# A token mixer's residual: from an addition on VectorE to identity matmuls on TensorE

## The chip, the cores and the metric

One Trainium2 chip, one of its cores. The metric is the device time of one execution in microseconds, median of the runs. The engines are TensorE (PE; its weight loads are listed as PEld), VectorE (DVE), ScalarE (ACT), GpSimd (POOL) and SyncE (SP), which issues most transfers. Engines wait for one another by semaphores.

## What is computed

The whole kernel is a small language model tower: a token mixer of four layers, attention, routed experts. The change is in the token mixer:

```python
B, T, D, INNER, N, L = (2, 2048, 256, 512, 64, 4)

def _layer(x, W_in_l, cw, cb, WB, WC, Dv, Wo, g, b):
    xp = x @ W_in_l.T
    x_in, x_gate = jnp.split(xp, 2, axis=-1)
    ...  # causal convolution of 4 taps over x_in, channel by channel
    u = _silu(jnp.transpose(xc, (0, 2, 1)))
    Bu = u @ WB.T
    ...  # h = 0.95 * h + 0.05 * Bu over the tokens
    y = hs @ WC.T + Dv * u
    y = y * _silu(x_gate)
    y = y @ Wo.T
    z = y + x
    mu = jnp.mean(z, axis=-1, keepdims=True)
    var = jnp.var(z, axis=-1, keepdims=True)
    return (z - mu) * jax.lax.rsqrt(var + 1e-05) * g + b

x = tok_emb[tokens] + pos_emb[jnp.arange(tokens.shape[1])][None]
for l in range(L):
    x = _layer(x, ...)
```

The line of interest is `z = y + x`, the residual.

## The kernel before

The mixer works in units of one layer, one batch row and one block of 512 tokens: 4 x 2 x 4 = 32 units, in the order of the list `PLACES`. Blocks of a batch row must follow one another within a layer, and a layer's block follows the same block of the layer before; two blocks are interleaved, so that the input of the next unit is usually ready long before (`turns_early`). In four units (1, 2, 29, 30) it is only ready late (`turns_late`).

The order of work on each engine is written out by hand, in the program's order of `unit(u)` of that engine:

- TensorE: `project(u, "inner")` (24 matmuls, L621 to L623: weights and input split into a high and a low part of type fp32r), `turn(u + 1)` (L609, transposes of the next input by the identity), `project_out(u - 1)` (L653), `project_b(u)` (L630, the projection to the state, which waits for u chunk by chunk), `project(u, "gate")` (24 more), `project_c(u)` (L639, L640).
- VectorE: `convolve(u)` (L470, 12 operations), `split_inputs(u + 1)` (L525), `row_stats(u - 1)` (L501 the residual addition into `z`, L505 to L513 statistics), `recur` (L480, the scan), `split_state` (L486), `add_skip` (L536), sometimes `split_weights` (L519) and `embed` (L458).
- ScalarE: copies out of the banks (L402, L350), `take_inputs` (x_whole and x_hi with the norm's gain and shift by column), silu (L412), and, ahead of the last gate copy, `normalise(u - 1)` (L387), which writes `z_hat`.
- GpSimd: `scale_of(u - 1)` (L297, L299), the product of y and gate (L324), `norm_rows(u - 1)` (L310, L314).

The input of a layer exists twice. As columns (`x_hi`, `x_lo`, channels on the partitions) it feeds the projections. As rows (`resid`, tokens on the partitions) it is kept for the residual: GpSimd's `norm_rows` applies gain and shift to `z_hat` again, row by row, and `resid` has one buffer for each of four chains (two batch rows, two interleaved blocks). Embeddings are gathered by GpSimd into `resid` (L271), 16 transfers ahead of the first unit for the first two blocks of each batch row; GpSimd then waits for `norm_rows_in` (g_row and b_row of all four layers) and scales `w_b` (L292), which TensorE's first `project_b` waits for. The projections out go to two PSUM banks, `ring_d`, each for two tiles of 128 tokens; a bank is free again when VectorE has added it into `z`.

Of the kernel before, what the change touches and what calls it, by code (L numbers as in the profile page):

```python
# [5 lines left out]
P = 128  # L6
# [25 lines left out]
def build_token_mixer(nc, d, h_out, used):  # L32
# [25 lines left out]
    CHAINS = STREAMS * B  # L58
# [41 lines left out]
    with ExitStack() as ctx:  # L100
# [13 lines left out]
        x_hi = [sb(f"tm_x_hi{b}", [P, KC, BLK], F32R) for b in range(B)]  # L114
        x_lo = [sb(f"tm_x_lo{b}", [P, KC, BLK], F32R) for b in range(B)]
# [11 lines left out]
        g_row = sb("tm_g_row", [P, L, D])  # L127
        b_row = sb("tm_b_row", [P, L, D])
        ident = sb("tm_ident", [P, P])
        decay = sb("tm_decay", [P, 1])  # L130
# [3 lines left out]
        resid = [sb(f"tm_resid{b}", [P, TB, D]) for b in range(CHAINS)]  # L134
# [6 lines left out]
        z = sb("tm_z", [P, TB, D])  # L141
# [25 lines left out]
        ident_zero = sem("tm_ident_zero")  # L167
        gather_begun = sem("tm_gather_begun")
        aggregation_begun = sem("tm_aggregation_begun")
        emb_in = [sem(f"tm_emb_in{q}") for q in range(CHAINS)]  # L170
# [8 lines left out]
        d_drained = event("tm_d_drained")  # L179
# [36 lines left out]
        def _(sp):  # L216
# [31 lines left out]
            sp.dma_start(g_row[:], d["ln_g"].partition_broadcast(P)).then_inc(norm_rows_in, 16)  # L248
            sp.dma_start(b_row[:], d["ln_b"].partition_broadcast(P)).then_inc(norm_rows_in, 16)
# [14 lines left out]
        def _(pool):  # L264
# [22 lines left out]
            for b in range(B):  # L287
                gather(UNIT_OF[0, b, 1])
# [12 lines left out]
            def norm_rows(u):  # L301
                l, b, blk = PLACES[u]
                rows = resid[chain(u)] if l < L - 1 else done[b]
                if l == L - 1:
                    pool.wait_ge(stored[b].sem, stored[b].at(16 * blk))
                else:
                    pool.wait_ge(d_drained.sem, d_drained.at((u + 1) * D_PER))
                for t in range(TB):
                    pool.wait_ge(z_hat_ready.sem, z_hat_ready.at(u * TB + t + 1))
                    pool.tensor_tensor(rows[:, t, :], z_hat[u % 2][:, t, :], g_row[:, l, :],  # L310
                                       ALU.mult).then_inc(scaled.sem, 1)
                for t in range(TB):
                    pool.wait_ge(scaled.sem, scaled.at(u * TB + t + 1))
                    pool.tensor_tensor(rows[:, t, :], rows[:, t, :], b_row[:, l, :],  # L314
                                       ALU.add).then_inc(rows_ready.sem, 1)

            for u in range(UNITS):
# [20 lines left out]
        def _(act):  # L338
# [2048 lines left out]
```

## Time and profile before

| | us |
|---|---|
| median of 3 runs | 3459.49 |
| lowest, highest | 3457.32, 3460.97 |
| the profiled execution | 3457.91 |
| its span, first to last instruction | 3456.2 |

| engine | busy us | share of the span |
|---|---|---|
| TensorE matmul | 3061.2 | 89% |
| TensorE weight load | 2208.1 | 64% |
| VectorE | 2573.6 | 74% |
| ScalarE | 1991.1 | 58% |
| GpSimd | 2125.5 | 61% |

The token mixer takes the first 900 us of the span; attention has most of the rest. The profile's matmuls are pipelined: the end of one is modelled and lies over the start of the next, so distances between starts tell the pace better than durations. A fp32 matmul of the mixer is two passes in the trace. The mean granted clock of TensorE was 0.963 of its full 2.4 GHz.

### The profile page before, as it was taken

The page shows a single profiled execution, that of the slowest core. Times are in us where ns is not written, and L with a number is a line of the kernel's source. Part 1 is how long each engine was busy: PE and PEld are TensorE (multiplying, and loading weights), DVE is VectorE, ACT ScalarE, POOL GpSimd, SP SyncE. Part 2 cuts the span into 40 slices and gives each one's busy share as a digit, 9 for nine tenths or more (in the row PEclk, how much of TensorE's full clock was granted, in tenths as well). Part 3 has the DMA queues.
Part 4 walks back from the last instruction along what each step waited for, and adds up shares of the span by engine and source line. Part 5 has one row for each costly group of instructions (what it writes and reads, how often), then busy time and mean ns, then how long its engine had stood idle before and what let it go on. Part 6 is the DMA issues. An engine that isn't in the chain of part 4 may idle for free. (4 is left out here: it accounts for less than half of the span.)

```text
span 3456.2 us, 58570 instructions
## 1 busy us (share of the span) xinstructions
PE 3061.2 (89%) x14262; PEld 2208.1 (64%) x14262; DVE 2573.6 (74%) x4834; ACT 1991.1 (58%) x3783; POOL 2125.5 (61%) x2649
## 2 busy tenths in 40 slices
PE   6999999998689999999999999999999999688297
PEld 4676777776356666666666666666666666466186
DVE  5888888887587787777777778778777777465654
ACT  4555555555356666667667666666666766300164
POOL 3565667565347777776777777777777777500154
PEclk9999999999889999999999999999999999899599
DMA  4000100000200000000000000000000000342244
GB/s 135 7 13 1 31 1 25 1 1 13 66 4 11 12 11 14 9 10 13 9 12 13 9 12 11 9 12 13 9 11 11 11 9 10 105 140 105 60 120 92
DMA packets 70833, 100.28 MB, mean 29 GB/s; under 512 B 16224, under 2 KB 48224, under 8 KB 70240
## 3 DMA queue, kind: packets, MB, share of 16 engines
q1 hardware_dynamic: 52320, 74.24, 7.2%
q0 software_dynamic: 7680, 12.72, 1.9%
q10 hardware_dynamic: 10496, 9.51, 0.8%
q8 instruction: 128, 2.10, 0.3%
q14 instruction: 209, 1.71, 0.2%
HBM read 62.50 MB, written 33.95 MB: 28 GB/s over the span
## 5 line engine op out<-in xcount | busy, mean ns | idle before, releaser
L1234 ACT ACTIVATE at_e<-at_ps_s 128x512 f32<-128x512 f32 (+3 forms) x1280 | 672.0, 530 | 409.2 <-PE at_ps_s L1340 387.5
L1128 POOL TENSOR_TENSOR at_e_lo<-at_e,at_e_hi 128x512 fp32r<-128x512 f32 x512 | 690.9, 1356 | 257.0 <-ACT at_e_hi L1238 204.1
L1304 DVE TENSOR_REDUCE at_part_max<-at_ps_max 128x1 f32<-128x512 f32 x768 | 520.0, 685 | 142.3 <-PE at_ps_max L1412 136.8
L1412 PE MATMUL at_ps_max<-at_k_hh,at_q_hl 128*128 128x512 f32 (+3 forms) x1280 | 502.6, 409 | 69.8 <-DVE at_k_lo L1285 38.3
L1319 DVE TENSOR_TENSOR at_e_lo<-at_e,at_e_hi 128x512 fp32r<-128x512 f32 (+3 forms) x768 | 511.5, 667 | 70.8 <-POOL at_e_hi L1145 67.4
L1145 POOL TENSOR_SCALAR at_e_hi<-at_e 128x512 fp32r<-128x512 f32 (+3 forms) x768 | 474.5, 618 | 145.3 <-POOL at_e L1141 97.3
L1339 PE MATMUL at_ps_s<-at_q_hl,at_k_hh 128*128 128x512 f32 (+3 forms) x1280 | 478.8, 374 | 41.3 <-ACT at_e_hi L1238 21.6
L1351 PE MATMUL at_ps_o<-at_e_hi,at_v_lo 128*66 128x512 f32 (+3 forms) x1280 | 473.5, 370 | 0.5 <-POOL at_e_hi L1145 0.5
L1354 PE MATMUL at_ps_o<-at_e_lo,at_v_hi 128*66 128x512 f32 (+3 forms) x1280 | 464.1, 363 | 9.9 <-DVE at_e_lo L1319 8.7
L1340 PE MATMUL at_ps_s<-at_q_hm,at_k_lo 128*128 128x512 f32 (+3 forms) x1280 | 469.5, 367 | 0.0
L1352 PE MATMUL at_ps_o<-at_e_hi,at_v_hi 128*66 128x512 f32 (+3 forms) x1280 | 461.4, 360 | 0.0
L470 DVE SCALAR_TENSOR_TENSOR tm_u<-tm_xin,tm_conv_w,tm_u 128x512 f32<-128x512 f32 x384 | 392.9, 1043 | 58.0 <-ACT tm_xin L350 48.9
L1412 PEld LDWEIGHTS at_ps_max<-at_k_hh,at_q_hl 128*128 128x128 f32 x1280 | 241.7, 191 | 172.5 <-issue 78.8
L1339 PEld LDWEIGHTS at_ps_s<-at_q_hl,at_k_hh 128*128 128x128 f32 x1280 | 242.7, 190 | 153.7 <-ACT at_e_hi L1238 35.0
L1300 DVE CUSTOM_DVE_ANT_0 at_ps_max<-at_ps_max,at_mask_qk 128x128 f32<-128x128 f32 (+3 forms) x512 | 252.9, 494 | 100.2 <-PE at_ps_max L1412 92.5
L1238 ACT ACTIVATE at_e_hi<-at_ps_s 128x512 fp32r<-128x512 f32 x512 | 303.7, 593 | 0.0
L1340 PEld LDWEIGHTS at_ps_s<-at_q_hm,at_k_lo 128*128 128x128 f32 x1280 | 242.8, 190 | 37.8
L324 POOL TENSOR_TENSOR tm_u<-tm_u,tm_gate 128x512 f32<-128x512 f32 x128 | 174.0, 1392 | 125.4 <-DVE tm_u L536 125.4
L1354 PEld LDWEIGHTS at_ps_o<-at_e_lo,at_v_hi 128*66 128x66 f32 x1280 | 175.7, 137 | 108.4 <-DVE at_e_lo L1319 19.6
L1141 POOL TENSOR_SCALAR_AFFINE_SELECT at_e<-at_e 128x128 f32<-128x128 f32 x512 | 184.5, 360 | 95.7 <-ACT at_e L1234 48.8
L1352 PEld LDWEIGHTS at_ps_o<-at_e_hi,at_v_hi 128*66 128x66 f32 x1280 | 175.7, 137 | 92.7 <-issue 9.3
L653 PE MATMUL tm_ring_d<-tm_w_out,tm_u 128*128 128x256 f32 x1024 | 227.2, 379 | 1.6 <-POOL tm_u L324 1.5
(248 smaller groups left out, 5918.9 us busy)
## 6 DMA issues: line engine op xcount, KB each, us to landing
attention_t<-at_o_sb SPq DMA_DIRECT2D x128, 128.0 KB
ro_o_slab<-attention_t SPq DMA_DIRECT2D x8, 2048.0 KB, 11.1
ex_w_up<-in_w_up SPq DMA_DIRECT2D x8, 768.0 KB, 4.2
ex_w_dn<-in_w_dn SPq DMA_DIRECT2D x8, 768.0 KB, 5.8
tm_done<-in_w_in SPq DMA_DIRECT2D x8, 512.0 KB, 4.8
h_mixed<-tm_done SPq DMA_DIRECT2D x8, 512.0 KB, 2.8
la_rows<-h_mixed SPq DMA_DIRECT2D x8, 512.0 KB, 4.6
ro_rows<-h_mixed SPq DMA_DIRECT2D x8, 512.0 KB, 5.2
```

What stands on the lines that cost most here:

```text
L470: dve.scalar_tensor_tensor(out=acc, in0=xin[:, c, j:j + BLK], scalar=conv_w[:, l, c, j:j + 1], in1=acc, op0=ALU.mult, op1=ALU.add).then_in ...
L1128: pool.tensor_tensor(e_lo[sn % E_RING][:, off:], e[sn % E_RING][:, off:], e_hi[sn % E_RING][:, off:].bitcast(F32), ALU.subtract).then_inc( ...
L1145: pool.tensor_scalar(e_hi[sn % E_RING][:, off:], e[sn % E_RING][:, off:], 1.0, 1.0, ALU.mult, ALU.mult).then_inc(e_rounded_pool.sem, 1)
L1234: act.activation(e[sn % E_RING][:, off:], ps_s[sn % S_RING][:, off:], ACT.Exp, scale=SCALE).then_inc(e_ready.sem, 1)
L1304: dve.tensor_reduce(part_max[:, i, u:u + 1], ps_max[n % MAX_RING][:, 0:w], AX.X, ALU.max).then_inc(max_read.sem, 1)
L1319: dve.tensor_tensor(e_lo[sn % E_RING][:, off:], e[sn % E_RING][:, off:], e_hi[sn % E_RING][:, off:].bitcast(F32), ALU.subtract).then_inc(e ...
L1339: pe.matmul(out[:, off:], k_hh[h][:, keys], q_hl[h][:, queries], start=True, stop=False)
L1340: pe.matmul(out[:, off:], k_lo[h][:, keys], q_hm[h][:, queries], start=False, stop=True).then_inc(s_full.sem, 1)
L1351: pe.matmul(out[:, off:], v_lo[b][:, kc, h, :], e_hi[i][:, off:], start=(kc == 0), stop=False)
L1352: pe.matmul(out[:, off:], v_hi[b][:, kc, h, :], e_hi[i][:, off:], start=False, stop=False)
L1354: pe.matmul(out[:, off:], v_hi[b][:, kc, h, :], e_lo[i][:, off:], start=False, stop=(s in ENDS)).then_inc(pv_done.sem, 1)
L1412: pe.matmul(ps_max[n % MAX_RING][:, 0:w], q_hl[hn][:, i * P:(i + 1) * P], k_hh[hn][:, u * QB:u * QB + w], start=True, stop=True).then_inc( ...
```

## The change

The rows for the residual go. `project_out` keeps the bank open after the four matmuls of a tile and adds x to it by four more: for each half k of the 256 channels the 128x128 block of x_hi, then of x_lo, is the stationary operand and a rounded identity `ident_r` the moving one, so that the block is transposed and added. x_hi and x_lo therefore live one unit longer and have three buffers where they had two. `row_stats` reads the bank, and so does `normalise`; a bank is free when `z_hat` is written. `z`, `resid` and `d_drained` are gone, `norm_rows` runs for the last layer only, g_row and b_row hold only that layer. Embeddings go to one buffer for each batch row, and the gather of a block follows the turn of the block before.

```diff
-        x_hi = [sb(f"tm_x_hi{b}", [P, KC, BLK], F32R) for b in range(B)]
-        x_lo = [sb(f"tm_x_lo{b}", [P, KC, BLK], F32R) for b in range(B)]
+        x_hi = [sb(f"tm_x_hi{i}", [P, KC, BLK], F32R) for i in range(X_RING)]
+        x_lo = [sb(f"tm_x_lo{i}", [P, KC, BLK], F32R) for i in range(X_RING)]
...
-            sp.dma_start(g_row[:], d["ln_g"].partition_broadcast(P)).then_inc(norm_rows_in, 16)
-            sp.dma_start(b_row[:], d["ln_b"].partition_broadcast(P)).then_inc(norm_rows_in, 16)
+            sp.dma_start(g_row[:], d["ln_g"][L - 1].partition_broadcast(P)).then_inc(norm_rows_in, 16)
+            sp.dma_start(b_row[:], d["ln_b"][L - 1].partition_broadcast(P)).then_inc(norm_rows_in, 16)
...
             pool.wait_ge(set_up, 3)
-            for b in range(B):
-                gather(UNIT_OF[0, b, 1])
             pool.wait_ge(norm_rows_in, 32)
...
-                if u >= 1:
+                if u - 1 in LAST_LAYER:
                     norm_rows(u - 1)
                 for b in range(B):
-                    for blk in range(STREAMS, BLOCKS):
-                        if u == UNIT_OF[L - 1, b, blk - STREAMS] + 1:
-
-                            pool.wait_ge(d_drained.sem, d_drained.at(u * D_PER))
-                            gather(UNIT_OF[0, b, blk])
+                    for blk in range(1, BLOCKS):
+                        old, new = UNIT_OF[0, b, blk - 1], UNIT_OF[0, b, blk]
+                        if u == max(old, 0):
+
+                            pool.wait_ge(a_full.sem, a_full.at(fill_no["turn", old, KC - 1] + 1))
+                            gather(new)
...
             def normalise(u):
 
-                act.wait_ge(rows_ready.sem, rows_ready.at((u - 1) * TB))
-                if u >= 2 and PLACES[u - 2][0] < L - 1:
+                if u - 2 in LAST_LAYER:
+                    act.wait_ge(scaled.sem, scaled.at((LAST_LAYER.index(u - 2) + 1) * TB))
+                elif u >= 2:
...
-                    act.activation(z_hat[u % 2][:, t, :], z[:, t, :], ACT.Identity, scale=rstd[:, t:t + 1],
+                    act.activation(z_hat[u % 2][:, t, :], ring_d[t // 2][:, t % 2, :], ACT.Identity, scale=rstd[:, t:t + 1],
                                    bias=shift[:, t:t + 1]).then_inc(z_hat_ready.sem, 1)
...
+            act.wait_ge(set_up, 3)
             round_weights(0)
             take_inputs(0)
+            act.activation(ident_r[:], ident[:], ACT.Copy).then_inc(ident_rounded, 1)
...
             def row_stats(u):
-                w = source(u)
+                for t in range(TB):
+                    dve.wait_ge(d_full.sem, d_full.at(u * D_PER + t // 2 + 1))
+                    dve.bn_stats(stats[:, t, :], ring_d[t // 2][:, t % 2, :]).then_inc(stat_step.sem, 1)
+                m = u * STAT_PER
                 dve.wait_ge(z_hat_ready.sem, z_hat_ready.at(u * TB))
-                for i in range(D_PER):
-                    n = u * D_PER + i
-                    dve.wait_ge(d_full.sem, d_full.at(n + 1))
...
-                    dve.tensor_tensor(z[:, 2 * i:2 * i + 2, :], ring_d[n % D_RING][:],
-                                      resid[chain(u)][:, 2 * i:2 * i + 2, :], ALU.add).then_inc(d_drained.sem, 1)
-                for t in range(TB):
-                    dve.wait_ge(d_drained.sem, d_drained.at(u * D_PER + t // 2 + 1))
-                    dve.bn_stats(stats[:, t, :], z[:, t, :]).then_inc(stat_step.sem, 1)
...
             def project_out(u):
                 l, y = PLACES[u][0], act_u[u % 2]
+                x_parts = [x[u % X_RING][:, k, :] for k in range(KC) for x in (x_hi, x_lo)]
                 for i in range(D_PER):
-                    n = u * D_PER + i
-
-                    pe.wait_ge(d_drained.sem, d_drained.at(n - D_RING + 1))
+
+                    pe.wait_ge(z_hat_ready.sem, z_hat_ready.at((u - 1) * TB + 2 * i + 2))
                     for j in range(2):
                         t = 2 * i + j
+                        ts = slice(t * P, (t + 1) * P)
                         for c in range(IC):
                             pe.wait_ge(y_ready.sem, y_ready.at(u * IC + c + 1))
-                            mm = pe.matmul(ring_d[n % D_RING][:, j, :], y[:, c, t * P:(t + 1) * P],
-                                           w_out[:, l, c, :], start=(c == 0), stop=(c == IC - 1))
+                            pe.matmul(ring_d[i][:, j, :], y[:, c, ts], w_out[:, l, c, :], start=(c == 0), stop=False)
+                        for n, x in enumerate(x_parts):
+                            ks = slice(n // 2 * P, (n // 2 + 1) * P)
+                            mm = pe.matmul(ring_d[i][:, j, ks], x[:, ts], ident_r[:], start=False,
+                                           stop=(n == len(x_parts) - 1))
                     mm.then_inc(d_full.sem, 1)
```

On TensorE, between the turn and the projection to the state, a unit had this before (`tm_ring_d` the banks of the projection out, `tm_u` the gated y and u, `tm_ring_c` the state's bank):

```order
L609 MATMUL tm_ring_a<-tm_ident,tm_resid 128x128 x8
L653 MATMUL tm_ring_d<-tm_w_out,tm_u 128x256 x16
L630 MATMUL tm_ring_c<-tm_u,tm_w_b 128x512 x4
L621 MATMUL tm_ring_a<-tm_x_hi,tm_w_in_hi 128x512
L622 MATMUL tm_ring_a<-tm_x_lo,tm_w_in_hi 128x512
```

Now the last of the four token tiles and what follows it reads like this (L637 stands for L653 of before, L613 for L630, L604 for L621, L640 is new):

```order
L637 MATMUL tm_ring_d<-tm_w_out,tm_u 128x256 x4
L640 MATMUL tm_ring_d<-tm_ident_r,tm_x_hi 128x128
L640 MATMUL tm_ring_d<-tm_ident_r,tm_x_lo 128x128
L640 MATMUL tm_ring_d<-tm_ident_r,tm_x_hi 128x128
L640 MATMUL tm_ring_d<-tm_ident_r,tm_x_lo 128x128
L613 MATMUL tm_ring_c<-tm_u,tm_w_b 128x512 x4
L604 MATMUL tm_ring_a<-tm_x_hi,tm_w_in_hi 128x512
L605 MATMUL tm_ring_a<-tm_x_lo,tm_w_in_hi 128x512
```

The group of L637 and its four L640 stands four times in a unit, all of it ahead of the projection to the state.

On GpSimd, from the end of its set-up into unit 2, before:

```order
L271 DMA tm_resid<-in_tok_emb,tm_ids 128x256 x16
L292 TENSOR_SCALAR tm_w_b<-tm_w_b 128x512 x4
L324 TENSOR_TENSOR tm_u<-tm_u,tm_gate 128x512 x4
L297 TENSOR_TENSOR tm_rstd<-tm_var_eps,tm_minus_half 128x4
L299 TENSOR_TENSOR tm_shift<-tm_minus_mean,tm_rstd 128x4
L324 TENSOR_TENSOR tm_u<-tm_u,tm_gate 128x512 x4
L310 TENSOR_TENSOR tm_resid<-tm_z_hat,tm_g_row 128x256 x4
L314 TENSOR_TENSOR tm_resid<-tm_resid,tm_b_row 128x256 x4
```

and now:

```order
L268 DMA tm_emb<-in_tok_emb,tm_ids 128x256 x8
L287 TENSOR_SCALAR tm_w_b<-tm_w_b 128x512 x4
L314 TENSOR_TENSOR tm_u<-tm_u,tm_gate 128x512 x4
L268 DMA tm_emb<-in_tok_emb,tm_ids 128x256 x4
L292 TENSOR_TENSOR tm_rstd<-tm_var_eps,tm_minus_half 128x4
L294 TENSOR_TENSOR tm_shift<-tm_minus_mean,tm_rstd 128x4
L314 TENSOR_TENSOR tm_u<-tm_u,tm_gate 128x512 x4
L268 DMA tm_emb<-in_tok_emb,tm_ids 128x256 x4
```

Eight of the gathers have moved behind the scaling of w_b (L287) and the products of units 0 and 1 (L314), and the two row operations of a unit are gone here.

## Rows read from the trace of the kernel before

**Rows 1.** Timeline, TensorE, unit 24: start us, us, engine line op out<-in xcount [idle].
```profile
672.11 1.04 PE L609 MATMUL tm_ring_a<-tm_ident,tm_z_hat 128*128 128x128 f32 x8
672.98 7.07 PE L653 MATMUL tm_ring_d<-tm_w_out,tm_u 128*128 128x256 f32 x32
679.89 2.74 PE L630 MATMUL tm_ring_c<-tm_u,tm_w_b 128*128 128x512 f32 x6
683.21 1.13 PE L630 MATMUL tm_ring_c<-tm_u,tm_w_b 128*128 128x512 f32 x2 [0.58 <-ACT tm_u L412]
...
689.65 0.45 PE L639 MATMUL tm_ring_c<-tm_hs_split,tm_w_c_hi 128*128 128x512 f32 x1
```
**Rows 2.** Waits, TensorE, 60 to 890 us: waiter, awaited, total us, times, longest.
```profile
PE tm_ring_c L630 <- ACT tm_u L412: 25.3, 30, 1.6
PE tm_ring_c L639 <- DVE tm_u L536: 11.6, 31, 0.4
```
**Rows 3.** Timeline, VectorE: convolutions of units 1, 5, 24, then unit 24's scan and split.
```profile
60.09 9.03 DVE L470 SCALAR_TENSOR_TENSOR tm_u<-tm_xin,tm_conv_w,tm_u 128x512 f32<-128x512 f32 x12
...
175.00 11.86 DVE L470 SCALAR_TENSOR_TENSOR tm_u<-tm_xin,tm_conv_w,tm_u 128x512 f32<-128x512 f32 x12
...
669.54 12.86 DVE L470 SCALAR_TENSOR_TENSOR tm_u<-tm_xin,tm_conv_w,tm_u 128x512 f32<-128x512 f32 x12 [1.96 <-ACT tm_xin L350]
...
686.82 1.27 DVE L480 TENSOR_TENSOR_SCAN tm_xin<-tm_decay,tm_state_tail,tm_ring_c 128x512 f32<-128x512 f32 x1
688.86 0.69 DVE L486 TENSOR_TENSOR tm_hs_split<-tm_xin,tm_hs_split 64x512 fp32r<-64x512 f32 x1 [0.76 <-ACT tm_hs_split L427]
```
**Rows 4.** Timeline, TensorE's weight loads in attention, fp32r operands.
```profile
1051.99 0.19 PEld L1340 LDWEIGHTS at_ps_s<-at_q_hm,at_k_lo 128*128 128x128 f32 x1
1052.10 0.19 PEld L1412 LDWEIGHTS at_ps_max<-at_k_hh,at_q_hl 128*128 128x128 f32 x1
1052.21 0.14 PEld L1351 LDWEIGHTS at_ps_o<-at_e_hi,at_v_lo 128*66 128x66 f32 x1
```
**Rows 5.** Timeline, TensorE in attention, matmuls with 66 columns to load.
```profile
1348.61 0.40 PE L1423 MATMUL at_ps_m<-at_ident_r,at_minus_max 128*66 128x128 f32 x4
1348.86 0.44 PE L1412 MATMUL at_ps_max<-at_k_hh,at_q_hl 128*128 128x512 f32 x1
```
**Rows 6.** Timeline, TensorE, unit 5.
```profile
185.44 1.12 PE L630 MATMUL tm_ring_c<-tm_u,tm_w_b 128*128 128x512 f32 x2 [1.58 <-ACT tm_u L412]
187.68 1.13 PE L630 MATMUL tm_ring_c<-tm_u,tm_w_b 128*128 128x512 f32 x2 [1.11 <-ACT tm_u L412]
```
**Rows 7.** Timeline, GpSimd, unit 24.
```profile
670.43 4.64 POOL L310 TENSOR_TENSOR tm_resid<-tm_z_hat,tm_g_row 128x256 f32<-128x256 f32 x4
675.03 4.58 POOL L314 TENSOR_TENSOR tm_resid<-tm_resid,tm_b_row 128x256 f32<-128x256 f32 x4
```
**Rows 8.** Timeline, the end of the mixer.
```profile
891.84 0.69 DVE L501 TENSOR_TENSOR tm_z<-tm_ring_d,tm_resid 128x512 f32<-128x512 f32 x1 [2.71 <-PE tm_ring_d L653]
892.45 1.40 DVE L505 BATCH_NORM_STATS2 tm_stats<-tm_z 128x6 f32<-128x256 f32 x4
...
894.73 1.02 POOL L297 TENSOR_TENSOR tm_rstd<-tm_var_eps,tm_minus_half 128x4 f32<-128x4 f32 x1 [3.34 <-DVE tm_minus_mean L513]
```
**Rows 9.** The head: timeline, and DMA issues (KB each, us to landing).
```profile
22.46 0.43 SPq L248 DMA_DIRECT2D tm_g_row<-in_ln_g  x1
22.93 0.43 SPq L249 DMA_DIRECT2D tm_b_row<-in_ln_b  x1
...
tm_g_row<-in_ln_g SPq DMA_DIRECT2D x1, 512.0 KB, 13.6
tm_b_row<-in_ln_b SPq DMA_DIRECT2D x1, 512.0 KB, 14.3
...
37.37 2.71 POOL L292 TENSOR_SCALAR tm_w_b<-tm_w_b 128x512 f32<-128x512 f32 x4 [11.67 <-DMA tm_b_row<-in_ln_b]
...
40.13 6.11 PE L630 MATMUL tm_ring_c<-tm_u,tm_w_b 128*128 128x512 f32 x8 [14.74 <-POOL tm_w_b L292]
```

More of the change, by code:

```diff
@@ L126, in build_token_mixer @@
         b_col = sb("tm_b_col", [P, L, KC])
-        g_row = sb("tm_g_row", [P, L, D])
-        b_row = sb("tm_b_row", [P, L, D])
+        g_row = sb("tm_g_row", [P, D])
+        b_row = sb("tm_b_row", [P, D])
         ident = sb("tm_ident", [P, P])
+        ident_r = sb("tm_ident_r", [P, P], F32R)
         decay = sb("tm_decay", [P, 1])
@@ L133, in build_token_mixer @@
         pos = sb("tm_pos", [P, TB, D])
-        resid = [sb(f"tm_resid{b}", [P, TB, D]) for b in range(CHAINS)]
+        emb = [sb(f"tm_emb{b}", [P, TB, D]) for b in range(B)]
         done = [sb(f"tm_done{b}", [P, TB, D]) for b in range(B)]
@@ L167, in build_token_mixer @@
         ident_zero = sem("tm_ident_zero")
+        ident_rounded = sem("tm_ident_rounded")
         gather_begun = sem("tm_gather_begun")
         aggregation_begun = sem("tm_aggregation_begun")
-        emb_in = [sem(f"tm_emb_in{q}") for q in range(CHAINS)]
+        emb_in = [sem(f"tm_emb_in{b}") for b in range(B)]
         emb_step = sem("tm_emb_step")
@@ L301, in norm_rows @@
             def norm_rows(u):
[L302 to L307, printed above, removed]
+                _, b, blk = PLACES[u]
+                n, rows = LAST_LAYER.index(u) * TB, done[b]
+                pool.wait_ge(stored[b].sem, stored[b].at(16 * blk))
                 for t in range(TB):
                     pool.wait_ge(z_hat_ready.sem, z_hat_ready.at(u * TB + t + 1))
-                    pool.tensor_tensor(rows[:, t, :], z_hat[u % 2][:, t, :], g_row[:, l, :],
-                                       ALU.mult).then_inc(scaled.sem, 1)
+                    pool.tensor_tensor(rows[:, t, :], z_hat[u % 2][:, t, :], g_row[:], ALU.mult).then_inc(scaled.sem, 1)
                 for t in range(TB):
-                    pool.wait_ge(scaled.sem, scaled.at(u * TB + t + 1))
-                    pool.tensor_tensor(rows[:, t, :], rows[:, t, :], b_row[:, l, :],
-                                       ALU.add).then_inc(rows_ready.sem, 1)
+                    pool.wait_ge(scaled.sem, scaled.at(n + t + 1))
+                    pool.tensor_tensor(rows[:, t, :], rows[:, t, :], b_row[:], ALU.add).then_inc(rows_ready.sem, 1)
             for u in range(UNITS):
@@ L367, in take_inputs @@
                     act.wait_ge(a_full.sem, a_full.at(n + 1))
-                    bank, x = ring_a[n % A_RING][:], x_hi[t % 2]
+                    bank, x = ring_a[n % A_RING][:], x_hi[t % X_RING]
                     if source(t) is None:
@@ L444, in _ @@
         def _(dve):
-            for ev in (emb_added, c_drained, d_drained, conv_step, state_kept,
+            for ev in (emb_added, c_drained, conv_step, state_kept,
                        stat_step, x_split,
@@ L521, in split_inputs @@
             def split_inputs(t):
-                x, lo = x_hi[t % 2], x_lo[t % 2]
+                x, lo = x_hi[t % X_RING], x_lo[t % X_RING]
                 for k in range(KC):
@@ L601, in turn @@
                     pe.wait_ge(emb_added.sem, emb_added.at(blk * B + b + 1))
-                    rows = resid[chain(t)]
+                    rows = emb[b]
                 else:
@@ L612, in project @@
             def project(u, what, chunks):
-                l, x, lo_x = PLACES[u][0], x_hi[u % 2], x_lo[u % 2]
+                l, x, lo_x = PLACES[u][0], x_hi[u % X_RING], x_lo[u % X_RING]
                 pe.wait_ge(a_drained.sem, a_drained.at(fill_no["turn", u, KC - 1] + 1))
```

25 lines of the change are left out of this document (8 added, 17 removed).

## The prediction

> **What bounds the kernel now.** Only the token mixer is touched, so I read one of its units closely and then count units. First the timeline of TensorE in unit 24 of 32 [rows 1]: projections out of unit 23 from 672.98 to 679.89 (32 passes, 0.216 us each), six passes of the projection to the state, a gap, two more passes from 683.21, the gate projections up to 689.65, then the four output chunks of the state. The reader is to see that TensorE stands still in two places only. Then the waits of TensorE over the stage [rows 2]: 25.3 us in 30 waits of L630 for ScalarE's silu (ACT tm_u), which itself follows the last convolution on VectorE [rows 3], and 11.6 us in 31 waits of L639 for L536, an exchange over a ring of two banks that the change doesn't touch. So a unit is TensorE's own work plus one wait for VectorE's convolution. Both engines are nearly full, and the change takes from the one and gives to the other. The wait of 25.3 us is all that more TensorE work could use up.
>
> The printed idle is a little too small. A pass of L630 is spaced 0.43 us (six in 2.74, of which the last is shown as 0.59 long), and the two after the gap span 1.13 = 0.43 + 0.59 + 0.11. So of the true gap 0.59 - 0.43 = 0.16 us is hidden by the modelled end and 0.11 by the early start: 0.58 printed is 0.85 real [rows 1]. Over 30 waits that is 25.3 + 30 x 0.27 = 33.4 us.
>
> **TensorE, added.** Each projection out gets 16 matmuls of 128 stationary columns and 128 moving ones (four token tiles, two halves, x_hi and x_lo), in type fp32r, standing before the projection to the state. Their cost is set by what is slower, streaming 128 columns or loading 128 weight columns. Three weight loads of this type stand 0.11 us apart where the matmuls between them have 128 columns [rows 4]. The eight transposes of unit 24, the same shape though not the same type, take 0.87 us to the next line's start, 0.109 each [rows 1]. Where only 66 columns are loaded, four matmuls with 128 moving columns take 0.25 us, 0.0625 each [rows 5]. So the load decides, and I take 0.109: 16 x 0.109 = 1.75 us a unit. The ends are 0.0625 (the load costs nothing, 1.0 us a unit; less isn't possible, as work is only added) and 0.17 (load and streaming one after the other, 0.109 + 0.0625, 2.7 us a unit); these loads and transposes are of the same shape [rows 1, 4], so I stay with the middle.
>
> The Trainium skill, TensorE: Matmul & The Clock Gate, section Back-to-back issue gap, states about 81 ns for a sustained load and matmul of 128 columns; by it the 16 would cost 1.30 us, and the sum would end near 3462.
>
> **What that does to the wait.** In unit 24 the third pair of L630 would start at 679.89 + 1.75 and the last pair at 682.46 + 1.75 = 684.2, while its operand came at 683.3. The wait of 0.85 is gone even if VectorE gained nothing. Waits run to 1.6 us for a single one [rows 2], below 1.75 too. Only units 5 and 9 wait longer in sum: in unit 5 1.58 and 1.11 us as printed [rows 6], 3.2 us real, since VectorE starts the convolution late, after splitting weights; there the convolution has to get shorter as well. It does: the 12 operations took 9.03 us where GpSimd was idle, 11.86 and 12.86 us where it worked [rows 3], and the work is norm_rows, 4.64 + 4.58 us a unit [rows 7], which stays in the last layer's 8 units alone. So all 33.4 us go. VectorE saves 3 us of convolution and 1.3 us of additions a unit, and it buys nothing beyond this: TensorE has no wait left that it could shorten. The sum over 31 projections out: 31 x 1.75 = 54.3 added, less 33.4, +20.9 us. In the four units that turn the next input late, ScalarE's normalise comes after the third gate copy, so the chain through it shifts by the same amount, and the sum holds there.
>
> **Covers.** Statistics read the bank: 1.40 us for four from SBUF now, 0.69 for a 512-element read of a bank [rows 8], so between 0.35 and 0.69 each. The last two can start only when TensorE ends the second bank. From there TensorE has 3.4 us of L630 (8 x 0.43) and 5.5 of gate work (from 684.2 to 689.65) before it needs hs_split [rows 1]; after L630 VectorE and ScalarE need the scan to L486's end, 689.55 - 686.82 = 2.7 us [rows 3]. So 5.5 - 2.7 = 2.8 of slack, and the new reads cost nothing; without it they would cost at most 1.4 us a unit. The scaling of ScalarE reads the bank now: no wait follows before the next turn. The bank is held until z_hat is written, in the gate phase, and the inner projections and the turn stand between that and the next projection out; so the new wait of TensorE on z_hat_ready, behind which L630 is queued, is over before TensorE comes to it. The ring of three x buffers keeps the input of the unit before and that of the next apart; no wait. Rounding the identity is one 128x128 copy on an idle ScalarE. Gathers move on GpSimd to units 0, 1 and the first layer's later units, after the y products; nothing is due there before scale_of, which waits for VectorE's statistics much later, as norm_rows and its 9.2 us ahead of it did.
>
> **The head.** TensorE's first L630 waits 14.74 us for GpSimd's scaling of w_b, which started at 37.37 when b_row had landed [rows 9]. g_row landed at 22.46 + 13.6 = 36.06 and b_row at 22.93 + 14.3 = 37.23, so 512 KB take 1.17 us at that full DMA load. The two now carry a quarter: 2 x 0.88 = 1.8 us less. Eight gathers of 128 KB are no longer in front: 1 MB, at that rate 2.3 us, more for their small rows. Bounds: 0 (the w_b transfers of small packets set the pace) and 5.6; the queue is in order up to b_row, so I take 4.5 us less.
>
> **The tail.** After the last projection out nothing hides: +1.75, less the second addition (892.45 - 891.84 = 0.6) and two of four statistics (0.7) that are done before [rows 8]: +0.4.
>
> **Sum.** The profiled execution took 3457.9 us, 1.6 below the median. 3457.9 + 20.9 + 0.4 - 4.5 = 3474.7, and on the scale of the median 3476.
>
> **Rivals.**
> Cheap loads, on the other side: if weight loads of fp32r hide wholly, 0.0625 each, a unit gets 1.0 us. 31.0 - 33.4 = -2.4, tail 1.0 - 1.3 = -0.3, head -4.5: 3457.9 - 7.2 + 1.6 = 3452, faster. It decides at 0.075 us per matmul (31 x 16 x 0.075 = 37 = 33.4 + the head's gain less the tail). Against it stand the loads 0.11 apart [rows 4]. Chance 0.06.
> Half-hidden loads, half way between the two prices, 0.086 each: a unit gets 1.37, 42.5 - 33.4 = +9.1, tail 0, head -4.5: 3457.9 + 4.6 + 1.6 = 3464, no difference. For it: the trace has no run of 16 loads of exactly this kind. Against it: the loads 0.11 apart [rows 4]. The skill's figure leads to the same side. Chance 0.10.
> Loads that do not overlap, 0.17 each: 31 x 2.7 = 83.7 - 33.4 = +50.3, tail +1.4, head -4.5: 3507. Against: the transposes. Chance 0.06.
> The relief doesn't come, VectorE's convolution being slow for another reason: units 5 and 9 keep 3.2 - 1.75 = 1.5 us each, +3. The head brings nothing: +4.5. Both in the forecast's range.
> That the change doesn't do what it says is excluded by the order of instructions.
>
> **How the numbers follow.** Forecast 3476, chance 0.70, own range 3466 to 3486. Cheap loads 0.06, half-hidden 0.10, not overlapped 0.06, something unseen 0.08 (split between both sides). The range of 8 in 10 takes in the forecast and the half-hidden case: 3459 to 3488. About 0.2% (7 us) is what a measurement of this kernel can tell from no change. Faster: 0.06 + 0.01. Same, 3453 to 3466: 0.10 + 0.04. Slower: the rest, 0.79.
>
> **What would show it.** TensorE: 512 new matmuls 0.109 us apart; L630's successor without a wait for ScalarE outside the head; a usual unit 0.9 us longer. VectorE: convolutions of 9 to 10 us, and waits for TensorE in the place of work. Head: the scaling of w_b starting near 33. Wrong would be: L630 still waiting, identity matmuls below 0.08 or above 0.13 us, a new wait of L640's line, or statistics that end after the gate projections.

## The result and the profile after

| | before | changed |
|---|---|---|
| median | 3460.23 us (6 runs, 3457.32 to 3467.70) | 3475.88 us (6 runs, 3467.99 to 3477.61) |
| profiled execution | 3457.91 | 3476.35 |
| its span | 3456.2 | 3474.6 |

The ratio is 1.0040, 95% interval 1.0026 to 1.0054: slower by 0.4%, and 3476 was predicted. The share of busy time shows how little shares say. VectorE and GpSimd lost 110 and 216 us of work, TensorE gained 44 us, and the kernel got slower.

```profile
PE 3104.8 (89%) x14774; PEld 2267.1 (65%) x14774; DVE 2463.7 (71%) x4770; ACT 1987.6 (57%) x3784; POOL 1909.5 (55%) x2457
```

**TensorE, unit 24** (timeline; start us, us, what, idle before). L592 is the turn, L637 the output projection, L640 the new identity matmul, L613 the projection to the state (L609, L653 and L630 in [rows 1]).

```profile
681.67 0.49 PE L592 MATMUL tm_ring_a<-tm_ident,tm_z_hat 128*128 128x128 f32 x3
682.00 1.89 PE L637 MATMUL tm_ring_d<-tm_w_out,tm_u 128*128 128x256 f32 x8
683.54 0.41 PE L640 MATMUL tm_ring_d<-tm_ident_r,tm_x_hi 128*128 128x128 f32 x1
683.79 0.27 PE L640 MATMUL tm_ring_d<-tm_ident_r,tm_x_lo 128*128 128x128 f32 x1
683.90 0.28 PE L640 MATMUL tm_ring_d<-tm_ident_r,tm_x_hi 128*128 128x128 f32 x1
684.01 0.27 PE L640 MATMUL tm_ring_d<-tm_ident_r,tm_x_lo 128*128 128x128 f32 x1
684.12 1.94 PE L637 MATMUL tm_ring_d<-tm_w_out,tm_u 128*128 128x256 f32 x8
...
690.64 3.65 PE L613 MATMUL tm_ring_c<-tm_u,tm_w_b 128*128 128x512 f32 x8
693.73 0.80 PE L604 MATMUL tm_ring_a<-tm_x_hi,tm_w_in_hi 128*128 128x512 f32 x1
...
699.61 0.39 PE L622 MATMUL tm_ring_c<-tm_hs_split,tm_w_c_hi 128*128 128x512 f32 x1
```

Three things are to be seen. The identity matmuls stand 0.11 us apart (the 0.25 after the first is the modelled end of the longer matmul ahead of it). The phase of the projection out takes 690.64 - 682.00 = 8.64 us where it took 679.89 - 672.98 = 6.91 [rows 1], 1.73 more. And the eight passes of L613 stand in one row, 3.09 us to L604 without a gap, where [rows 1] had 6, a gap of 0.58 printed, and 2. The unit as a whole, from its first inner projection to that of the next, went from 25.78 to 26.65 us.

**TensorE's waits**, 60 to 930 us. The row of L630 for ScalarE's silu, 25.3 us in [rows 2], has no successor. L622 for L519 is the exchange of L639 for L536 in [rows 2], as it was.

```profile
PE tm_ring_c L622 <- DVE tm_u L519: 11.5, 31, 0.4
PE tm_ring_a L604 <- issue: 6.7, 3, 2.2
PE tm_ring_a L592 <- ACT tm_z_hat L379: 4.6, 4, 1.2
PE tm_ring_a L604 <- DVE tm_x_lo L508: 2.4, 1, 2.4
```

**VectorE, unit 24** (timeline), beside [rows 3].

```profile
678.58 9.76 DVE L464 SCALAR_TENSOR_TENSOR tm_u<-tm_xin,tm_conv_w,tm_u 128x512 f32<-128x512 f32 x12 [1.97 <-ACT tm_xin L341]
...
689.45 0.76 DVE L487 BATCH_NORM_STATS2 tm_stats<-tm_ring_d 128x6 f32<-128x256 f32 x2
690.85 0.76 DVE L487 BATCH_NORM_STATS2 tm_stats<-tm_ring_d 128x6 f32<-128x256 f32 x2 [0.63 <-PE tm_ring_d L640]
...
694.33 1.28 DVE L474 TENSOR_TENSOR_SCAN tm_xin<-tm_decay,tm_state_tail,tm_ring_c 128x512 f32<-128x512 f32 x1 [1.94 <-PE tm_ring_c L613]
696.93 0.69 DVE L480 TENSOR_TENSOR tm_hs_split<-tm_xin,tm_hs_split 64x512 fp32r<-64x512 f32 x1 [1.32 <-ACT tm_hs_split L419]
```

The convolution fell from 12.86 to 9.76 us, and what VectorE saved it now spends waiting for TensorE: 0.63 us ahead of the second pair of statistics, 1.94 us ahead of the scan. The split of the state ends at 697.6, 2 us before TensorE asks for it at 699.61.

**The head and the end of the mixer** (timelines, beside [rows 9] and [rows 8]).

```profile
33.61 3.43 POOL L287 TENSOR_SCALAR tm_w_b<-tm_w_b 128x512 f32<-128x512 f32 x4 [20.11 <-DMA tm_b_row<-in_ln_b]
37.10 1.22 PE L613 MATMUL tm_ring_c<-tm_u,tm_w_b 128*128 128x512 f32 x1 [9.94 <-POOL tm_w_b L287]
...
910.27 1.02 POOL L292 TENSOR_TENSOR tm_rstd<-tm_var_eps,tm_minus_half 128x4 f32<-128x4 f32 x1 [3.82 <-DVE tm_minus_mean L496]
```

Where the 18.4 us between the two profiled executions stand: the first inner projection of unit 1 began at 50.42 (before 54.25), -3.8; from there to that of unit 31 it takes 18.7 us longer; the rest of the mixer to tm_rstd adds 0.6. So tm_rstd comes 910.27 - 894.73 = 15.5 us later. The span grew by another 2.9 us in attention and routing, whose code is the same. In the traces of the experiments below that stretch took between 0.2 us less and 6.6 us more than before, in no order that follows the edits, so nothing ties it to the change; its cause stays open. Differences of a few us between two traces can lie there alone.

### The profile page after: what moved, and what is told of

Its sections match the earlier page's. It is cut to its first block and busy times, and to the rows that moved or that the text cites. A ratio compares the mean times of both kernels' runs of the same rounds, so it can differ in the third digit from the quotient of the medians.

```text
span 3474.6 us, 59248 instructions
## 1 busy us (share of the span) xinstructions
PE 3104.8 (89%) x14774; PEld 2267.1 (65%) x14774; DVE 2463.7 (71%) x4770; ACT 1987.6 (57%) x3784; POOL 1909.5 (55%) x2457
## 5 line engine op out<-in xcount | busy, mean ns | idle before, releaser
L464 DVE SCALAR_TENSOR_TENSOR tm_u<-tm_xin,tm_conv_w,tm_u 128x512 f32<-128x512 f32 x384 | 319.4, 852 | 61.8 <-ACT tm_xin L341 52.7
L314 POOL TENSOR_TENSOR tm_u<-tm_u,tm_gate 128x512 f32<-128x512 f32 x128 | 174.0, 1392 | 234.2 <-DVE tm_u L519 234.2
L637 PE MATMUL tm_ring_d<-tm_w_out,tm_u 128*128 128x256 f32 x1024 | 247.8, 384 | 1.6 <-POOL tm_u L314 1.5
```

Of the source, the lines that this page charges most:

```text
L464: dve.scalar_tensor_tensor(out=acc, in0=xin[:, c, j:j + BLK], scalar=conv_w[:, l, c, j:j + 1], in1=acc, op0=ALU.mult, op1=ALU.add).then_in ...
```

## The experiments

Times of before in the first four: 3458.7 us (17 runs); in the last four 3458.73 (14 runs). Theory: a TensorE matmul of the identity costs its 0.11 us, always; GpSimd's row work slows VectorE's convolution and thereby makes TensorE wait; the new TensorE work alone would have used up nearly all of these waits. Rivals: the price is in streaming or somewhere else than the 512 matmuls; the waits vanish only thanks to the faster convolution; the convolution is slow for another reason.

**The price, taken away.**

```diff
-                            pe.matmul(ring_d[i][:, j, :], y[:, c, ts], w_out[:, l, c, :], start=(c == 0), stop=False)
-                        for n, x in enumerate(x_parts):
-                            ks = slice(n // 2 * P, (n // 2 + 1) * P)
-                            mm = pe.matmul(ring_d[i][:, j, ks], x[:, ts], ident_r[:], start=False,
-                                           stop=(n == len(x_parts) - 1))
+                            mm = pe.matmul(ring_d[i][:, j, :], y[:, c, ts], w_out[:, l, c, :], start=(c == 0), stop=(c == IC - 1))
```

> The changed kernel without its 512 identity matmuls (left out: the residual, so z = y). Theory (TensorE bounds a unit, each identity matmul costs its weight load of 0.109 us, 1.75 us a unit, and the shorter convolution has removed the wait of the projection to the state): 32 x 1.75 = 56 us less than the changed kernel, of which the 8 units in which GpSimd still writes rows give back a wait of about 0.9 us each, 7 us. So about 3476 - 56 + 7 = 3427 us. Rival (VectorE still bounds the unit, and the extra matmuls only filled a hole): 3460 us or more, and large waits for ScalarE's silu on TensorE.

Measured: 3428.88 us (3426.63 to 3430.62), ratio 0.9916 (0.9901 to 0.9930). The rest of the change, taken alone, is worth 30 us, and the identity matmuls cost 47. Its unit 24 takes 24.88 us, 1.77 less than in the changed kernel: 0.111 for each of 16. The 47 are less than 32 x 1.77 = 57, because waits that these matmuls filled are open again in seven units, 8.3 us in all by the distances of the starts (6.1 as printed). Six of the seven (12, 13, 18, 19, 28, 29) are those in which GpSimd still makes rows for the last layer, and the convolution takes 12.8 to 13.6 us; the seventh is unit 1. Waits of TensorE in this kernel:

```profile
PE tm_ring_c L613 <- ACT tm_u L404: 6.1, 7, 1.4
```

**The price, doubled.**

```diff
-                x_parts = [x[u % X_RING][:, k, :] for k in range(KC) for x in (x_hi, x_lo)]
+                x_parts = [x[u % X_RING][:, k, :] for k in range(KC) for x in (x_hi, x_lo, x_hi, x_lo)]
-                            ks = slice(n // 2 * P, (n // 2 + 1) * P)
+                            ks = slice(n // 4 * P, (n // 4 + 1) * P)
```

> The changed kernel with every identity matmul done twice (the residual is then added twice). Theory: nothing hides them any more, so 512 more at 0.109 us each, +56 us: 3532 us, and together with the kernel that has none a line whose second half is steeper than its first by the 7 us of the first. Rival (half-hidden loads, 0.086): +44 us, 3520. Rival (VectorE or the bank bounds the unit): less than +30 us.

Measured: 3533.80 us (3532.83 to 3535.03), ratio 1.0221 (1.0206 to 1.0236). 57.9 us for 512 more matmuls is 0.113 each; unit 24 takes 28.44 us, 1.79 more. With no wait left in the way, the second 16 cost what the first 16 did.

**Load or stream?** The moving identity is set beside zeros, so that a matmul streams 256 columns for the same 128 loaded.

```diff
-        ident_r = sb("tm_ident_r", [P, P], F32R)
+        ident_r = sb("tm_ident_r", [P, 3 * P], F32R)
-                            mm = pe.matmul(ring_d[i][:, j, ks], x[:, ts], ident_r[:], start=False,
+                            at = P - n // 2 * P
+                            mm = pe.matmul(ring_d[i][:, j, :], x[:, ts], ident_r[:, at:at + 2 * P], start=False,
```

> The changed kernel with 256 moving columns in each identity matmul instead of 128 (identity beside zeros, so the other half of the channels gets zeros added); the same 512 weight loads. Theory (the load sets the cost): the step goes from 0.109 to 0.12 us as for the 256-column matmuls of this type in the expert stage, +5 us, 3481 us. Rival (streaming sets the cost): 0.107 more each, +27 to +55 us, 3503 us or more.

Measured: 3484.87 us (3480.25 to 3489.74), ratio 1.0078 (1.0064 to 1.0091), 9 us over the changed kernel, where 5 were expected. In the traces only 2.8 of it stand in units 1 to 30 (unit 24 takes 26.73 us, 0.08 more); the head (1.6), unit 31 and the tail at a granted clock of 0.96 and not 1.00 (1.6) and the stretch behind the mixer (2.1) have most of the rest. Timeline of TensorE, the last tile of unit 24:

```profile
693.86 0.47 PE L642 MATMUL tm_ring_d<-tm_ident_r,tm_x_hi 128*128 128x256 f32 x1
694.17 0.28 PE L642 MATMUL tm_ring_d<-tm_ident_r,tm_x_lo 128*128 128x256 f32 x1
694.29 0.28 PE L642 MATMUL tm_ring_d<-tm_ident_r,tm_x_hi 128*128 128x256 f32 x1
694.40 0.28 PE L642 MATMUL tm_ring_d<-tm_ident_r,tm_x_lo 128*128 128x256 f32 x1
694.52 0.59 PE L615 MATMUL tm_ring_c<-tm_u,tm_w_b 128*128 128x512 f32 x1
```

Steps of 0.12 with twice the streaming, against 0.11. Had streaming been the price, or come on top of the load, these would stand 0.17 apart (0.11 and 0.0625 more) or further. So the load of 128 columns sets the pace of the identity matmuls with 128 moving columns, as [rows 4, 5] suggested. Whether load or streaming sets the 0.12 isn't shown: by [rows 5], 256 columns alone would be an estimated 2 x 0.0625.

**Half of the price into a known gap.** Of the 16 matmuls, the four of the first token tile of each bank go into the output phase of the state (`project_c`, four chunks of two passes), ahead of its third and its fourth chunk, where TensorE waits for L519. The group of the bank is opened by the first of them, with a 256 wide moving operand.

```diff
+            def add_early(u, i):
+                pe.wait_ge(z_hat_ready.sem, z_hat_ready.at((u - 1) * TB + 2 * i + 2))
+                ts = slice(2 * i * P, (2 * i + 1) * P)
+                pe.matmul(ring_d[i][:, 0, :], x_hi[u % X_RING][:, 0, ts], ident_r[:], start=True, stop=False)
+                for k, x in ((0, x_lo), (1, x_hi), (1, x_lo)):
+                    pe.matmul(ring_d[i][:, 0, k * P:(k + 1) * P], x[u % X_RING][:, k, ts], ident_r[:, 0:P],
...
+                    if c >= 2:
+                        add_early(u, c - 2)
```

> The changed kernel with 8 of the 16 identity matmuls of a unit moved ahead into the output phase of the state, four before its third chunk and four before its fourth, where TensorE waits 0.64 and 0.19 us for VectorE's add_skip. Theory: the projection out gets 8 x 0.109 = 0.87 us shorter, the fourth chunk 0.25 us later: 0.62 us a unit, 31 x 0.62 = 19 us less, 3457 us. Rival (VectorE bounds the unit): no change, 3476 us. If the new wait on z_hat holds TensorE in this phase, slower than 3476.

Measured: 3460.69 us (3457.40 to 3463.24, 11 runs), ratio 1.0005 (0.9996 to 1.0013): 15 us of the price are gone, some 4 us fewer than expected. Timeline of TensorE in its unit 24, from the second chunk's last pass to the fourth chunk:

```profile
685.15 0.39 PE L634 MATMUL tm_ring_c<-tm_hs_split,tm_w_c_lo 128*128 128x512 f32 x1
...
685.92 0.50 PE L633 MATMUL tm_ring_c<-tm_hs_split,tm_w_c_hi 128*128 128x512 f32 x1
686.26 0.39 PE L634 MATMUL tm_ring_c<-tm_hs_split,tm_w_c_lo 128*128 128x512 f32 x1
...
686.89 0.45 PE L633 MATMUL tm_ring_c<-tm_hs_split,tm_w_c_hi 128*128 128x512 f32 x1
```

The gaps' sizes tell what is free. In the changed kernel the last pass of the second chunk starts at 700.31 and the third chunk at 701.08, 0.77 later, where back-to-back passes stand 0.23 apart: room for 0.54 us. From the third chunk's second pass to the fourth chunk it is 0.32, room for 0.09. Four matmuls are 0.44. The first four are free: the third chunk still starts 0.77 after the second's last pass. The second four stretch the 0.32 to 0.63. The output phase of the state is 0.25 longer in all, the projection out 0.89 shorter (7.75 against 8.64), and unit 24 takes 26.03 us, 0.62 less than in the changed kernel, just as expected. So the missing 4 us are not in the usual unit. In the traces, the first inner projection of unit 1 begins 2.7 us later than in the changed kernel, unit 31 and the tail take 1.4 us more at a granted clock of 0.92 and not 1.00, and the stretch behind the mixer takes 3.7 us more; units 1 to 30 together take 21.2 less.

**The head alone.** In the kernel before, GpSimd scales w_b before it waits for the rows.

```diff
-            pool.wait_ge(norm_rows_in, 32)
...
                 pool.tensor_scalar(w_b[:, l], w_b[:, l], INP, 1.0, ALU.mult, ALU.mult).then_inc(w_b_scaled, 1)
+            pool.wait_ge(norm_rows_in, 32)
```

> The kernel before with one line moved: GpSimd scales the output weights (w_b, tile by tile) before it waits for the two rows g_row and b_row, not after. The prediction gave the head 4.5 us on the ground that TensorE's first L630 waits for this scaling, and the scaling for the rows' landing (37.37). If the rows' landing holds the head, the scaling starts when the weights themselves are there, about 4 us earlier, and the kernel takes 3 to 6 us less than the kernel before: near 3455. Rival: the weights or the gate work set the start anyway, the wait for the rows was only the last of several that end together, and the time stays at 3460.

Measured: 3449.92 us (3446.93 to 3453.86, 10 runs), ratio 0.9975 (0.9966 to 0.9984). 8.8 us for one moved line, more than either reading gave. Timeline of this kernel:

```profile
26.06 4.08 POOL L291 TENSOR_SCALAR tm_w_b<-tm_w_b 128x512 f32<-128x512 f32 x4
...
30.73 6.23 PE L630 MATMUL tm_ring_c<-tm_u,tm_w_b 128*128 128x512 f32 x8 [4.71 <-ACT tm_u L412]
```

The weights were there by 26, not at 33 as I had assumed, and TensorE starts L630 at 30.73 in place of 40.13, now behind ScalarE's silu. The rows' landing had held the whole head for 9.4 us. The changed kernel keeps that wait and only shortens it.

**The relief without the price.** In the kernel before, GpSimd makes the residual rows for the last layer's units only (in the others, the rows stay those of the embeddings).

```diff
-                if u >= 1:
+                if u >= 1 and PLACES[u - 1][0] == L - 1:
...
-                act.wait_ge(rows_ready.sem, rows_ready.at((u - 1) * TB))
-                if u >= 2 and PLACES[u - 2][0] < L - 1:
+                if u - 2 in LAST_LAYER:
+                    act.wait_ge(scaled.sem, scaled.at((LAST_LAYER.index(u - 2) + 1) * TB))
+                elif u >= 2:
```

> The kernel before with GpSimd's residual rows made for the last layer's 8 units only, and the waits for them taken away elsewhere; the part left out is norm_rows of the first three layers, so the second addition there adds a stale residual. No identity matmul is in it: it is the relief of the change without its price. Theory (GpSimd's row work slows VectorE's convolution, and that alone makes TensorE wait): convolutions fall from about 12 us to 9 to 10 in 24 units, the waits of L630 for ScalarE vanish there and stay in the last layer's 8 units, about 0.9 us each; so 33.4 less 7 = 26 to 27 us come off, near 3433. Rival (the convolution is slow for another reason, or the wait is replaced at once by another): within 5 us of 3460.

Measured: 3435.44 us (3434.55 to 3440.28), ratio 0.9937 (0.9921 to 0.9952), 23.3 us less; in its trace the mixer ends 27.5 us earlier than before, and the stretch behind it takes 5.4 more. Timeline of VectorE in its unit 24:

```profile
645.60 9.76 DVE L472 SCALAR_TENSOR_TENSOR tm_u<-tm_xin,tm_conv_w,tm_u 128x512 f32<-128x512 f32 x12 [1.97 <-ACT tm_xin L351]
```

Its waits of TensorE:

```profile
PE tm_ring_c L629 <- ACT tm_u L414: 6.1, 7, 1.4
```

25.3 us in 30 waits have become 6.1 in 7, in the same seven units as in the kernel without identity matmuls. GpSimd's row work was the cause of 23 of the 30 waits, and six of the seven stand where it still does row work. The seventh, in unit 1, has another cause, since the convolution takes 9.03 us there in both kernels.

**The price without the relief.** The changed kernel, with GpSimd doing the row work again in every layer, into a buffer that nobody reads; ScalarE's `normalise` waits for its first half, as it waited in before for the rows.

```diff
+                elif u >= 1:
...
+                    for t in range(TB):
+                        pool.wait_ge(z_hat_ready.sem, z_hat_ready.at((u - 1) * TB + t + 1))
+                        pool.tensor_tensor(idle_rows[:, t, :], z_hat[(u - 1) % 2][:, t, :], g_row[:],
+                                           ALU.mult).then_inc(idle_scaled, 1)
+                    for t in range(TB):
+                        pool.wait_ge(idle_scaled, n + t + 1)
+                        pool.tensor_tensor(idle_rows[:, t, :], idle_rows[:, t, :], b_row[:],
+                                           ALU.add).then_inc(idle_added, 1)
```

> The changed kernel with the row work done again on GpSimd in all layers, into rows that nobody uses: the price of the change without GpSimd's relief (outputs are unaffected). The prediction says that the relief buys nothing beyond units 5 and 9, since 1.75 us of new TensorE work covers the convolution's lateness elsewhere: convolutions back at about 12 us, TensorE waits for ScalarE again in units 5 and 9 only, 1.5 us each, 3476 + 3 = 3479. Rival (the relief is what keeps the changed kernel's waits away): waits of 0.5 us or more in most of the 31 units, 3490 or more.

Measured: 3479.64 us (3478.88 to 3484.80), ratio 1.0065 (1.0051 to 1.0078), 3.8 over the changed kernel. Timelines of VectorE and of TensorE in its unit 24:

```profile
681.91 12.81 DVE L483 SCALAR_TENSOR_TENSOR tm_u<-tm_xin,tm_conv_w,tm_u 128x512 f32<-128x512 f32 x12 [1.96 <-ACT tm_xin L359]
...
694.00 3.65 PE L632 MATMUL tm_ring_c<-tm_u,tm_w_b 128*128 128x512 f32 x8
```

Its waits of TensorE, the row of L632 for ScalarE:

```profile
PE tm_ring_c L632 <- ACT tm_u L423: 2.2, 2, 1.1
```

This shows the price without the relief in one unit. The convolution takes 12.81 us again, 3 us more than in the changed kernel, ending at 694.72, and the projection to the state still stands in one piece of eight passes. The unit takes 26.67 us against 26.65. Two waits came back, in units 5 and 9, and only those units are longer: 28.12 and 28.15 against 26.63 and 26.67.

**A version that beats both.** Six matmuls ahead of the third chunk, two ahead of the fourth, and the early scaling of w_b.

```diff
+                    if c == 2:
+                        add_early(u, 0, range(0, 4))
+                        add_early(u, 1, range(0, 2))
+                    if c == 3:
+                        add_early(u, 1, range(2, 4))
```

> The changed kernel with 8 of 16 identity matmuls a unit moved into the projection of the unit's inner channels, six ahead of its third chunk and two ahead of its fourth (e4_fill had four and four), and with the early scaling of the output weights of e5_before_head. If the exchange over the ring of two banks leaves TensorE idle there, each early matmul costs nothing until its gap is full. With half of the 1.75 us hidden, 31 x 0.85 = 26 us come off 3476, and the head gives up to 3 more: 3447 to 3450, below both kernels. Rival: the early work only pushes the chain of exchanges behind it, as four and four did in part, and it stays at 3460.

Measured: 3445.17 us (3443.16 to 3448.68), ratio 0.9962 (0.9948 to 0.9975) to before, 30.7 us under the changed kernel. Timeline of TensorE in its unit 24:

```profile
674.35 0.39 PE L637 MATMUL tm_ring_c<-tm_hs_split,tm_w_c_lo 128*128 128x512 f32 x1
674.58 0.28 PE L624 MATMUL tm_ring_d<-tm_ident_r,tm_x_hi 128*128 128x256 f32 x1
...
675.24 0.45 PE L636 MATMUL tm_ring_c<-tm_hs_split,tm_w_c_hi 128*128 128x512 f32 x1
675.53 0.39 PE L637 MATMUL tm_ring_c<-tm_hs_split,tm_w_c_lo 128*128 128x512 f32 x1
675.76 0.22 PE L624 MATMUL tm_ring_d<-tm_ident_r,tm_x_hi 128*128 128x128 f32 x1
675.82 0.27 PE L624 MATMUL tm_ring_d<-tm_ident_r,tm_x_lo 128*128 128x128 f32 x1
675.93 0.45 PE L636 MATMUL tm_ring_c<-tm_hs_split,tm_w_c_hi 128*128 128x512 f32 x1
```

The second chunk's last pass to the third chunk is now 0.89 us against 0.77, so six matmuls cost 0.12 there. The projection out is 0.89 shorter, and the unit takes 25.83 us: 0.82 less than the changed kernel's, and 0.05 more than before. Its lead over before lies in the head (the first inner projection of unit 1 at 46.04 against 54.25), in units 5 and 9 (25.8 against 28.2), and in about 4 us over other units whose waits were long or that fell behind a slow clock, units 4, 14, 20 and 30 above all; the stretch behind the mixer gives 5.3 back in its trace. Against the kernel before with the early scaling alone, it is 4.8 us faster. The intervals of the ratios overlap (0.9948 to 0.9975, 0.9966 to 0.9984), but the single runs hardly do (3443.16 to 3448.68 against 3446.93 to 3453.86): that it is faster is likely, by how much is not settled.

## Why the prediction was right, and where it was off

| step of the prediction | predicted | shown |
|---|---|---|
| an identity matmul | 0.109 us, set by the load | 0.111 to 0.113; load, not streaming |
| a usual unit | +0.90 | +0.87 (25.78 to 26.65) |
| waits of L630 for ScalarE | all gone | all gone outside the head |
| convolution | 9 to 10 us | 9.76 in unit 24 |
| relief beyond units 5 and 9 | nothing | nothing |
| units 1 to 30 | 30 x 1.75 - 33.4 = +19.1 | +18.7, of it about 1.5 by a clock that fell |
| statistics from the bank | free, 0.35 to 0.69 each | free; 0.38 each in pairs (0.76 for two) |
| head | -4.5 | -3.8 in this trace, 2.4 on average of six |
| unit 31 and tail | 1.75 + 0.4 = +2.2 | +0.6 |
| attention and routing | 0 | +2.9, cause open |

The core held: the change puts 1.75 us of work a unit on the one engine with hardly any idle time, and takes 0.85 us of waiting from it. With that price paid, what VectorE and GpSimd gain is not on the path. The experiments without price and without relief show each half by itself, and they don't add up: the relief alone is worth 23 us, the price on top of everything else 47, and with the price paid the relief is worth 4.

Three terms were off, and partly cancel. **The head** was oversized. b_row landed 11.3 us after its issue at 22.10, so at 33.4 against 37.2: 3.8 us earlier. But the six traces whose head is the changed kernel's have the scaling start at 33.61 to 35.88 us, 34.8 on average, and the two with the head of before at 37.37 and 37.91. So the usual gain is nearer to 2.9 than to 4.5, and 0.4 to 0.7 of it goes again, as the four scalings take 3.1 to 3.4 us in place of 2.71. The step "the queue is in order up to b_row, so I take 4.5 us less" gave the eight gathers over 2.3 us; beside the 1.8 of the two rows about 1.1 is left for them.

**The tail** has a different reason. From unit 31's first inner projection to its last output bank the granted clock was 0.95 before and 1.00 after. 0.05 of 35.4 us is 1.8, about what the forecast is over by there. And **a clock term** was missing altogether in the other direction: unit 2 is 2.11 us longer. In before its wait ahead of L630 was 0.91 us as printed, 1.17 by the starts, so 1.77 - 1.17 = 0.6 was due, and 1.5 came with a clock of 0.93 where before had 0.99. Without it, units 1 to 30 would stand at an estimated +17.2. Stretches of before, unit 2 and the tail (start:end, length, busy us of PE, PEld, DVE, ACT, POOL, then granted clock, DMA share, GB/s):

```profile
84.01:114.03 30.02, 25.21 (x104) 18.54 (x105) 22.66 (x34) 15.35 (x27) 15.43 (x14) 0.99 0.00 1
...
856.46:891.84 35.38, 33.40 (x128) 24.72 (x128) 21.54 (x34) 12.47 (x22) 22.92 (x24) 0.95 0.00 1
```

And the same two stretches of the changed kernel:

```profile
81.02:113.15 32.13, 28.36 (x120) 21.55 (x121) 18.43 (x32) 15.11 (x27) 11.24 (x10) 0.93 0.06 17
...
871.35:908.70 37.35, 35.31 (x160) 27.33 (x160) 17.78 (x34) 12.22 (x22) 14.22 (x16) 1.00 0.04 14
```

Neither is an accident of one trace. Unit 31 and the tail take 38.3 us at 0.96 in before and in its two variants among the experiments, and 38.9 at 1.00 in the changed kernel and in the one with the idle rows. Unit 2 repeats in the same way, as the last section shows.

The total of 3476 met the 3475.88 more closely than its terms deserve, and that is luck: head, tail, clock and the stretch behind the mixer were each off by 1 to 3 us, with both signs.

The rivals: cheap loads (3452) and half-hidden loads (3464) fall with the 0.111 us, and with them the figure of about 81 ns that the Trainium skill, TensorE: Matmul & The Clock Gate, section Back-to-back issue gap, gives for a load and matmul of 128 columns; the trace disagrees, and the measurement decides for this type of operand. Loads that do not overlap (3507) fall with the run of 256 moving columns. "The relief doesn't come" is the one whose price was right even as its premise was not: taken away by hand, it costs 3.8 us, where +3 was written.

## What to carry to other kernels

Before work is moved from an engine with idle time to one with little, sum the waits that the new work can fill, at their true length (starts against starts, not the printed idle), and set them against its price: here 16 x 0.111 = 1.77 us of price met 0.85 us of wait. Relief of a feeder engine and new work on the fed one compete for the same wait and must not be counted twice. Where such work is wanted all the same, put it into a gap that has another cause, only as much as fits it, and look at the head for one wait that stands ahead of work which doesn't need it: moving one line there gave 8.8 us, over half of what the whole change cost.

## What was not expected of the hardware

**The same gap, with and without a fall of the clock.** In both kernels TensorE stands idle for 2.40 us ahead of unit 2, behind VectorE's split of x. In before the granted clock stayed at 1.00, the 2.4 GHz level; in the changed kernel it fell to 0.50, 1.2 GHz, right behind the gap. Ahead of unit 3 there is such a gap again, of 2.24 us, and there the clock fell in before as well, for over 6 us. Stretches of 1 us in before, with the columns as above, around the gap ahead of unit 2 and then around that ahead of unit 3:

```profile
83.00:84.00 1.00, 0.00 (x0) 0.01 (x1) 1.00 (x2) 0.00 (x0) 0.21 (x1) 1.00 0.00 0
84.00:85.00 1.00, 0.98 (x4) 0.84 (x5) 1.00 (x2) 0.00 (x0) 0.50 (x1) 1.00 0.00 0
85.00:86.00 1.00, 1.00 (x6) 0.81 (x5) 0.08 (x1) 0.26 (x1) 1.00 (x2) 1.00 0.00 0
...
113.00:114.00 1.00, 0.00 (x0) 0.00 (x0) 1.00 (x2) 0.00 (x0) 0.39 (x1) 0.64 0.00 0
114.00:115.00 1.00, 0.96 (x2) 0.84 (x3) 1.00 (x2) 0.00 (x0) 0.32 (x1) 0.50 0.00 0
```

The changed kernel around the gap ahead of unit 2:

```profile
80.00:81.00 1.00, 0.00 (x0) 0.01 (x1) 1.00 (x2) 0.00 (x0) 0.22 (x1) 1.00 0.00 0
81.00:82.00 1.00, 0.98 (x3) 0.86 (x4) 1.00 (x2) 0.00 (x0) 0.50 (x1) 0.68 0.00 0
82.00:83.00 1.00, 1.00 (x3) 0.71 (x3) 0.08 (x1) 0.00 (x0) 1.00 (x2) 0.50 0.00 0
```

The busy times in the gap are alike to 0.01. It is tempting to blame the moment, which came 3 us earlier, but the other traces don't bear that out. With the early scaling alone, the kernel of before reached unit 1 9.3 us earlier, and its unit 2 ran at 0.99 all the same (30.00 us against 30.02). The five traces in which unit 2 ran at 0.90 to 0.96 reached unit 1 at 50.42 to 53.63 us: the changed kernel, and those with no, doubled and wide identity matmuls and with the idle rows. The two with early matmuls reached it at 53.12 and at 46.04 and had no such fall (29.59 and 29.61 us). The identity matmuls by themselves don't decide it either, as the kernel that has none fell too. So a unit behind such a gap can come out 1 to 2 us longer, it does so again in kernels that order their work alike, and what decides it stays open.

**A shared slowdown with no wait in it.** VectorE's convolution took 0.81 us an operation beside an idle residual path and 1.07 beside GpSimd's two row operations (9.76 and 12.81 over 12), with identical operands and no semaphore between the two. It works the other way too: GpSimd's scaling of w_b took 2.71 us before, with VectorE idle, 3.43 in the changed kernel beside VectorE's split of w_c, and 4.08 beside VectorE's convolution in the kernel with only the early scaling. Which resource they share, no run here tells.
